# Third group's places, second choices' slots and their scatters, placed later among the last attention's steps

### What is the reference?

```python
gates, idx = jax.lax.top_k(scores, k)                     # k = 2
masks = jax.nn.one_hot(idx, E, dtype=jnp.int32)
counts = masks.sum(0)
offsets = jnp.concatenate([jnp.zeros((1, E), jnp.int32), jnp.cumsum(counts, 0)[:-1]], 0)
loc = jnp.cumsum(masks, 0) - 1 + offsets[None]
loc_sel = (loc * masks).sum(-1)
keep = loc_sel < C                                        # C = 640
pos = jnp.where(keep, idx * C + loc_sel, E * C)
buf = jnp.zeros((E * C + 1, D), x.dtype).at[pos.reshape(-1)].set(xk)
disp = buf[:E * C].reshape(E, C, D)
h = jax.nn.silu(jnp.einsum('ecd,ehd->ech', disp, fc1_w) + fc1_b[:, None, :])
y = jnp.einsum('ech,ehd->ecd', h, fc2_w) + fc2_b[:, None, :]
combined = jnp.sum(gates[..., None] * ybuf[pos], axis=1)
```

### Which lines change?

Only tables change. `PLACES`, `FIRSTS`, `SECONDS_SLOT` and `SECONDS` name the slot in which a step stands on its engine. The third group's places go from slot 86 to 89, its first-choice scatters from slots 86 and 87 to slot 90, the slots of the second choices from 88 to 91, and their 12 scatters from slots 87 to 95 to slots 92 to 97. Within a slot VectorE takes attention steps first, then places, then the second choices' slots; GpSimd takes attention steps first, then scatters. The steps of `ATT[3]` stay where they were.

```diff
-PLACES = {1: 77, 2: 86, 3: 100}
-FIRSTS = [76, 76, 76, 77, 77, 77, 78, 78, 86, 86, 87, 87, 101, 101, 103, 104]
-SECONDS_SLOT = 88
-SECONDS = [87, 87, 89, 89, 90, 90, 90, 90, 90, 90, 93, 95]
+PLACES = {1: 77, 2: 89, 3: 100}
+FIRSTS = [76, 76, 76, 77, 77, 77, 78, 78, 90, 90, 90, 90, 101, 101, 103, 104]
+SECONDS_SLOT = 91
+SECONDS = [92, 92, 93, 95, 95, 97, 97, 97, 97, 97, 97, 97]
```

### What did one profiled run look like?

How to read it: one execution, slowest core, us unless ns; L and a number is a source line. 1 busy time by engine, 2 the same in 40 slices (tenths; PEclk the granted TensorE clock), 3 DMA queues, 4 the chain that set the end, 5 groups by cost and what they waited for, 6 DMA issues and landing times.

```text
span 445.9 us, 6057 instructions
## 1 busy us (share of the span) xinstructions
PE 337.9 (76%) x1767; PEld 228.8 (51%) x1767; DVE 311.4 (70%) x951; ACT 253.9 (57%) x444; POOL 218.9 (49%) x237
## 2 busy tenths in 40 slices
PE   1536757598987899987999999841639899999580
PEld 1212333264564564754666776640439666768560
DVE  4689998977999799999994677477058211216846
ACT  1857436978758789689656755510207466564012
POOL 4435855383446547418263133626744735556423
PEclk9998656989999799999899999885558999999796
DMA  4779980000000000000000000200120412116623
GB/s 125 218 216 303 345 264 1 0 1 0 1 1 0 1 1 0 1 3 0 0 1 2 1 1 12 69 17 31 46 65 26 118 49 78 54 59 221 201 85 94
DMA packets 34466, 30.25 MB, mean 68 GB/s; under 512 B 5832, under 2 KB 26375, under 8 KB 34432
## 3 DMA queue, kind: packets, MB, share of 16 engines
q1 hardware_dynamic: 32040, 25.79, 19.7%
q0 software_dynamic: 2304, 4.04, 2.7%
q10 hardware_dynamic: 88, 0.03, 0.0%
HBM read 16.88 MB, written 13.67 MB: 68 GB/s over the span
## 4 chain that ended last, share of the span: by engine, by line
PE 49%; DVE 22%; ACT 10%; issue 9%; POOL 4%; DMA 4%; DVEq 1%; POOLq 0%; ACTq 0%
PE bank L1569 10%; PE bank L1560 8%; PE bank L1791 6%; PE bank L1803 6%; PE bank L1551 4%; ACT a L1334 3%; DVE bank L587 3%; POOL slots_in L1211 3%; DVE acc L691 2%; DVE h L600 2%; DVE hc L635 2%; DVE stats L446 2%; PE bank L1650 1%; PE bank L1824 1%; PE bank L1648 1%
## 5 line engine op out<-in xcount | busy, mean ns | idle before, releaser
L1223 POOL TENSOR_TENSOR yD<-yD,hc 128x512 f32<-128x512 f32 x64 | 83.5, 1305 | 78.9 <-DVE hc L635 72.5
L600 DVE TENSOR_TENSOR_SCAN h<-a,bank 128x512 f32<-128x512 f32 x64 | 77.7, 1214 | 1.5 <-ACT a L1334 1.1
L1560 PE MATMUL bank<-yD,w 128*128 128x512 f32 x128 | 70.7, 636 | 9.5 <-ACT hid L1355 9.5
L1569 PE MATMUL bank<-w,hid 128*128 128x128 f32 x512 | 71.7, 285 | 1.4 <-DVE acc L691 1.4
L1569 PEld LDWEIGHTS bank<-w,hid 128*128 128x128 f32 x512 | 65.8, 198 | 13.3 <-issue 9.0
L1551 PE MATMUL bank<-rows,selid 99*128 99x512 bf16 x128 | 50.2, 453 | 17.1 <-DVE h L600 8.8
L1355 ACT ACTIVATE hid<-bank,cols 128x512 f32<-128x512 f32 x64 | 43.1, 683 | 25.6 <-PE bank L1560 13.1
L587 DVE TENSOR_TENSOR bank<-bank,u 128x512 f32<-128x512 f32 x64 | 43.5, 680 | 10.7 <-PE bank L1551 10.5
L1181 POOL TENSOR_TENSOR rstd<-vpe,nhalf 128x4 f32<-128x4 f32 (+1 forms) x19 | 21.0, 1105 | 58.1 <-DVE nmr L456 44.9
L1551 PEld LDWEIGHTS bank<-rows,selid 99*128 99x128 bf16 x128 | 13.8, 108 | 61.0 <-DVE hc L635 22.6
L635 DVE TENSOR_TENSOR hc<-h,bank 128x512 f32<-128x512 f32 x64 | 43.3, 676 | 1.1 <-PE bank L1551 1.1
(11 more groups left out here) (242 smaller groups left out, 590.5 us busy)
## 6 DMA issues: line engine op xcount, KB each, us to landing
y_more<-yslot SPq DMA_DIRECT2D x12, 256.0 KB, 4.3
slots_in<-yslot SPq DMA_DIRECT2D x10, 258.0 KB, 5.2
xe_tok<-slots_in SPq DMA_DIRECT2D x8, 258.0 KB, 2.8
y_rows<-yslot SPq DMA_DIRECT2D x8, 256.0 KB, 4.3
x_tok<-in_x_dram SPq DMA_DIRECT2D x4, 256.0 KB, 3.8
w<-in_L_attn_up_w_dram SPq DMA_DIRECT2D x1, 1024.0 KB
yD<-y_rows SPq DMA_DIRECT2D x4, 256.0 KB, 4.1
xT<-y_rows SPq DMA_DIRECT2D x4, 256.0 KB, 5.0
```

The costliest lines, as they stand in the source:

```text
L600: ins = v.tensor_tensor_scan(state_of(k), decay_of(k).rearrange("p j n -> p (j n)"), drive_of(k), 0.0, ALU.mult, ALU.add)
L1223: pool.tensor_tensor(grp(yD, g), grp(yD, g), read_of(k), ALU.add).then_inc(summed, 1)
L1560: pe.matmul(bank[UP_BANKS[f % 2]][:, 0:width(g)], w1[:, e, f * P:(f + 1) * P], grp(yD, g), start=True, stop=True).then_inc(up_ps, 1)
L1569: ins = pe.matmul(bank[DOWN_BANK][:, j * P:(j + 1) * P], hid[:, m % 2, f, j * P:(j + 1) * P], w2[:, e, f, :], start=(f == 0), stop=(f == F ...
```

### How long did it take before?

| what | value |
|---|---|
| median of 3 runs | 450.45 us (448.19 to 450.6) |
| span of the profiled execution | 445.9 us |
| PE / DVE / ACT / POOL busy | 337.9 (76%) / 311.4 (70%) / 253.9 (57%) / 218.9 (49%) us |
| chain that ended last | PE 49%, DVE 22%, ACT 10%, issue 9%, POOL 4%, DMA 4% |
| POOL scatter into `slots_in` (L1211) x32 | 31.8 us busy, 992 ns each |
| POOL inverse root (L1181) x19 | 21.0 us busy, 1105 ns each |
| granted TensorE clock, 302 to 334 us | 0.50 |

### What was expected?

The prediction took GpSimd's scatters, feeding the load of the early slots, as the bound. 12.1 us further behind a root 5.3 us earlier gave 6.8 us later: 450.45 + 6.8 = 457.2 us, between 454.2 and 459.8.

### What happened to the run time?

The kernel now needs 1.5% more time.

The changed kernel took 456.92 us (median of 4 runs, 453.66 to 459.48) against 450.15 us of the kernel before in 4 runs beside it: a ratio of 1.0154, 95% interval 1.0079 to 1.0229. It is slower, by 0.8 to 2.3%, which is 3.6 to 10.3 us.

The account below looks back on a forecast made before the run.

Parts of the forecast that it names:

- The bound of the stretch: GpSimd's scatters feed the load of the early slots, ending at 333.40; TensorE's early transposes and last group's counting wait for it.
- VectorE's part: On VectorE, third group's places leave the residual add (3.2 us), second choices' slots the centring (2.1): attention 5.3 us earlier.
- GpSimd's part: On GpSimd, 8 scatters of 1.27 us plus copy and bias add, 1.95: last scatter 12.1 us further behind the root.
- The sum: Last scatter 12.1 us further behind a root 5.3 us earlier: it and everything behind the load 6.8 us later, 457.2 us.
- The other side: Last group's own chain, not the load, releases the counting: 5.3 us come through whole, 445.2 us; chance of faster 0.02.

### Why was the prediction right?

**The cause of the outcome.** The kernel became slower (ratio 1.0154, interval 1.0079 to 1.0229; 456.92 against 450.15 us) because GpSimd takes its steps in order, and nine of the twelve second-choice scatters came to stand behind the inverse root of the attention's result, where only one had stood before. With the scatters' slots moved alone, and all slots worked out as early as before, the kernel took 465.77 us (ratio 1.0308), and its last scatter started 12.1 us later, counted from the mixture's last add on VectorE, the last work ahead of the changed slots (43.80 against 31.72 us). The scatters gate the load of the early slots (`xe_early`), the load gates TensorE's early transposes, and the last group's counting stands behind those in TensorE's order.

**The bound of the stretch.** The prediction took the load of the early slots, not the last group's own attention, as what released the counting. That held: in the changed kernel TensorE waited 13.4 us for this load, and 1.4 us before.

**What VectorE's part gives.** Forecast for an earlier root was 3.2 us for the third group's places taken out from ahead of the residual add, and 2.1 us for the second choices' slots taken out from ahead of the centring, 5.3 us together at the root. From the mixture's last add, the residual add came 3.3 us sooner and the root 5.6 us (24.89 against 30.48). With the second choices moved alone the root came 2.15 us sooner (28.33). Both terms were right within 0.3 us.

**What GpSimd's part costs.** Forecast was 8 scatters of 1.27 us and the copy with the bias add, 1.95 us, 12.1 us together. The distance from the root to the last scatter grew from 1.24 to 13.34 us, by 12.1 us. That the sum met to a tenth is in part luck: with the last seven scatters put ahead of the copy and the bias add, the last scatter started 1.76 us sooner, so this term was 0.2 us smaller than forecast, and the steps from scatter to scatter made up for it (1.41 us for the first behind the root, 1.28 us for the others).

**The sum.** 12.1 less 5.6 is 6.5 us: the last scatter started 6.5 us later (38.23 against 31.72), the load ended 6.4 us later (44.39 against 37.99), and the late experts (the first work that has every scatter behind it) began 6.5 us later. Forecast were 6.8. The medians differ by 6.77 us, but that closeness says little: four runs of the changed kernel lie from 453.7 to 459.5 us, and the interval of the ratio reaches from 3.6 to 10.3 us. The same kernel differs from itself by as much as the change costs: two of the four spans of the changed kernel were 451.3 and 451.9 us, the other two 457.4 and 457.5, and 19 later runs of the kernel before took from 445.9 to 458.52 us, with a median of 453.06. The traces, counted from the mixture's last add, are the better evidence: from there to the end it was 150.5 us before and 157.4 after.

**The other side.** The way in which it could have become faster was that the last group's own chain released the counting. It was not so, but only by a little. In the kernel before, the one-hot (the last group's own chain) was ready at 334.29 and the counting matmul, held by the load, started at 335.20: the two chains were 0.9 us apart. A faster attention behind an unchanged load gains nothing, an earlier load alone at most these 0.9 us, and a later load costs its full length. The two chains were also tied in a second place: one scatter stood behind the root, and GpSimd stood idle for 1.65 us until VectorE had the root's input ready. With GpSimd's order kept, a faster attention could thus bring the load forward by at most those 1.65 us (an estimate from that row; not tried). With all twelve scatters ahead of the root it was the other way round: the last scatter came 2.1 us later than before (33.80 against 31.72), but the root came 4.3 us later and the counting matmul 3.4 us (43.2 against 39.8), now released by the one-hot. By its trace that kernel was slower than before as well, by 3.7 us at the late experts and 3.9 us at the end, counted from the mixture's last add; its time, 453.84 us against a median of 453.06 us of the 19 runs beside it (ratio 1.0108, interval 1.0064 to 1.0151), is weaker evidence.

**What stays open.** With the scatters' slots moved alone, 2.2 us more than the 12.4 us at the start of the late experts were lost behind it. Its first expert steps, from 371.58 to 383.29, took 11.7 us; the same steps took 10.0 us before. The same eight matmuls (L1791) took 5.40 us at its start and 3.70 us before. The granted clock was 0.87 there (371 to 384 us) and 1.00 before (353 to 363 us). That these two belong together was not tried apart.

### What carries over to other kernels?

Where one engine runs two chains in a fixed order, here a series of DMA issues at 1.28 us each and a short step that another chain waits for, look for the place where both arrive together. Moving the short step ahead or behind only shifts the wait, and what is at stake is the number of instructions that change sides times their pace. Ask of every step that is to be "moved out of the way" what waits for its last part, and count how many instructions of its series end up behind a step whose input comes late. Where two chains meet, a gain on the one that arrives first is worth nothing, and a gain on the one that arrives last is worth at most the distance between them, 0.9 us here.

### What did the runs show of the hardware?

- An indirect DMA of one 128-row tile kept GpSimd busy for 0.97 or 0.98 us as a rule and the next one began 1.28 us after it, in all six traces; the first of a series, behind a pause or another step, took up to 1.10 us, with up to 1.41 us to the next. The Trainium skill, "DMA: Bandwidth & Descriptors", section "Latency and other measured facts", gives about 1 us to the first byte of a transfer that GpSimd issues and puts it down to the emission by the Q7 (GpSimd's processors). No row here shows a first byte; what the rows show is GpSimd busy for that time per scatter, and 2.2 to 2.4 us from the start of the last one to its landing.
- Identical instructions ahead of the changed slots ended up to 8.3 us apart: M, the start of the mixture's last add on VectorE, lay at 293.4, 295.3, 295.4, 299.9, 300.0 and 301.7 us in the six traces. Up to 40 us they ran alike, with TensorE's clock granted at 1.00 (2.4 GHz); the drift was there by the mixture's first accumulations (104.1 us before, 108.5 us in the changed kernel). Between lies the stretch in which the granted clock falls. In it the two executions were granted nearly the same mean, 0.72 and 0.74 from 40 to 100 us, but not at the same time: 0.62, 0.61 and 0.91 before, and 0.94, 0.50 and 0.79 in the changed kernel, in the three thirds. The low level fell on different work. The kernel with its last seven scatters ahead of the copy and the bias add had the same three figures as the changed kernel, 0.94, 0.50 and 0.79, and the same M within 0.06 us. That the clock is the cause of the drift was not tested; the clock and the drift were only seen together.
